# LoRA projection and memory FFN on one core: the first weight tile in four parts, earlier residual loads, another VectorE order at the seam, eight banks at the end

## The edit

Five things:

1. The first weight tile is loaded in four column parts of 256, interleaved with the first eight tiles of x; ScalarE and VectorE split part by part, TensorE waits for a part every two k. Its 16 low-rank matmuls move behind the tile's 24.
2. `load_r(0)` waits for the last tile but one instead of the last, and for the h stores of the last batch alone; the wait for all h stores stands ahead of `load_r(16)`. For that `r_h` and `o_st` trade places over the old weight slots.
3. At the end of the main stage VectorE makes the last h tile (`finish`) ahead of the row sums of the one before (`add_sums`).
4. The copy and split of the last batch's early query come after the normalisation, turns and z of the same step, the split one step later.
5. In the tail, tiles 6 and 7 of batch 6 and all of batch 7 use eight PSUM banks instead of four, with the waits to match.

```diff
-        r_h = at(at_wsp + 8 * K, "r_h", [P, 4, S])
-        o_st = at(at_wsp + 16 * K, "o_st", [P, 4, S])
+        o_st = at(at_wsp + 8 * K, "o_st", [P, 4, S])
+        r_h = at(at_wsp + 16 * K, "r_h", [P, 4, S])
...
+            if b == NB - 2 and o in (6, 7):
+                return u_ps[o - 6]
...
-            return (q_ps, aux_bank, u_ps[2], u_ps[3])[o % 4]
+            return (s_ps, wz_ps, aux_bank, u_ps[3], u_ps[0], u_ps[1], u_ps[2], q_ps)[o % 8]
...
                 if n == 0:
-                    sp.wait_ge(main_done, TILES)
-                    sp.wait_ge(wl_ready, TILES)
-                    stored(NPAIR - 1)
+                    sp.wait_ge(main_done, TILES - 1)
+                    stored(h_index(NPAIR - 1, M5, HT - 1) + 1)
+                if n == KT:
+                    stored(4 * HT * NPAIR)
...
             sp.dma_start(ids_sb[:], ids).then_inc(ids_in, 16)
+            load_first(0)
             load_x11(0)
-            load_t(0)
             load_x11(1)
+            load_first(1)
             load_x11(2)
+            load_x11(3)
+            load_first(2)
+            load_x11(4)
+            load_first(3)
+            for k in range(5, HT):
+                load_x11(k)
             sp.wait_ge(ids_in, 16)
             load_a(0)
-            for k in range(3, HT):
-                load_x11(k)
             load_t(1)
...
-                    if k == 4 and c == 1:
-                        query_sum(EARLY)
-                    if k == 5 and c == 1:
-                        query_lo(EARLY)
...
+                    if k == 4 and c == 1:
+                        query_sum(EARLY)
+                    if k == 6 and c == 1:
+                        query_lo(EARLY)
...
+            finish(TILES - 1)
             add_sums(TILES - 2)
-            finish(TILES - 1)
             split_wu_lo(7)
...
-                    if k == 0:
+                    if g == 0 and k % 2 == 0 and k < 6:
+                        pe.wait_ge(first_lo, k // 2 + 1)
+                    if k == (6 if g == 0 else 0):
                         pe.wait_ge(wl_ready, g + 1)
...
-                    if o == 0 and q in (M1, M2, M7, M4):
+                    if o == 0 and g > 0 and q in (M1, M2, M7, M4):
                         lora_a_step(p, q, k)
...
+                if g == 0:
+                    for k in range(HT):
+                        lora_a_step(0, M1, k)
...
+                elif b == NB - 2 and o in (6, 7):
+                    pe.wait_ge(wtl_ready, (NB - 1) * TT + o - 3)
+                elif b == NB - 2 and o == 8:
+                    pe.wait_ge(last6_ready, 5)
...
-                elif o < 2:
-                    pe.wait_ge(last6_ready, BY_DVE - (o == 1))
-                elif o < 4:
-                    pe.wait_ge(ev_ready, KT - BY_DVE - (o == 3))
-                else:
-                    pe.wait_ge(last7_ready, o - 3)
+                elif o in (2, 4, 5, 7):
+                    pe.wait_ge(last6_ready, {2: 6, 4: 7, 5: 8, 7: 9}[o])
+                elif o in (3, 6):
+                    pe.wait_ge(ev_ready, {3: 6, 6: 7}[o])
+                elif o >= 8:
+                    pe.wait_ge(last7_ready, o - 7)
```

More of the change, by code:

```diff
@@ L324, in bass_adaln_ffn @@
         pool6_ready = sem("pool6_ready")
+        first_in = [sem(f"first_in{i}") for i in range(3)]
+        first_hi = sem("first_hi")
+        first_lo = sem("first_lo")
         gated_act = sem("gated_act")
@@ L617, in load_t, with load_first @@
                 sp.dma_start(t_res[:, o, :], w[o, :, 0:WT]).then_inc(t_moved[o], 16)
+            def load_first(j):
+                f = slice(j * WT // 4, (j + 1) * WT // 4)
+                if j < 3:
+                    sp.dma_start(t_res[:, 0, f], w[0, :, f]).then_inc(first_in[j], 16)
+                else:
+                    sp.dma_start(t_res[:, 0, f], w[0, :, f]).then_inc(t_moved[0], 16)
             def load_x11(k):
@@ L628, in load_h, with stored @@
                 if k == 0 and c % 2 == 0:
-                    stored(c // 2)
+                    stored(4 * HT * (c // 2 + 1))
                 sp.dma_start(hraw[:, m % 4, :], h_dram[c, k]).then_inc(hr_in[m % 4], 16)
-            def stored(p):
-                done = 4 * HT * (p + 1)
+            def stored(done):
                 for i in range(NST):
@@ L1029, in h_hi, with first_w_hi @@
                 to_hi(h_sp[m % 4][:, 0, :], hraw[:, m % 4, :]).then_inc(hh_ready, 1)
+            def first_w_hi(j):
+                f = slice(j * WT // 4, (j + 1) * WT // 4)
+                if j < 3:
+                    act.wait_ge(first_in[j], 16)
+                    to_hi(wsp[:, 0, 0, f], t_res[:, 0, f]).then_inc(first_hi, 1)
+                else:
+                    act.wait_ge(t_moved[0], 16)
+                    to_hi(wsp[:, 0, 0, f], t_res[:, 0, f]).then_inc(wh_ready, 1)
             act.wait_ge(consts, 1)
@@ L1033, in _ @@
             split_x_hi(0, M1, 0)
-            split_w_hi(0)
+            first_w_hi(0)
             split_x_hi(0, M1, 1)
             split_x_hi(0, M1, 2)
+            first_w_hi(1)
+            split_x_hi(0, M1, 3)
+            split_x_hi(0, M1, 4)
+            first_w_hi(2)
+            split_x_hi(0, M1, 5)
+            first_w_hi(3)
+            split_x_hi(0, M1, 6)
+            split_x_hi(0, M1, 7)
             act.wait_ge(consts, 3)
             split_a_hi(0)
-            for k in range(3, HT):
-                split_x_hi(0, M1, k)
             split_w_hi(1)
@@ L1211, in _ @@
                         sigmoid_learned(b)
-                    if k == 4 and c == 1:
-                        query_copy(EARLY)
-                    if k == 5 and c == 1:
-                        query_hi(EARLY)
                     if k in MASK_AT:
@@ L1227, in _ @@
                         z_hi(b, Z_AT[k])
+                    if k == 4 and c == 1:
+                        query_copy(EARLY)
+                    if k == 6 and c == 1:
+                        query_hi(EARLY)
                 if step > 0:
@@ L1402, in h_lo, with first_w_lo @@
                 lo(h_sp[m % 4][:, 1, :], hraw[:, m % 4, :], h_sp[m % 4][:, 0, :]).then_inc(hl_ready, 1)
+            def first_w_lo(j):
+                f = slice(j * WT // 4, (j + 1) * WT // 4)
+                if j < 3:
+                    dve.wait_ge(first_hi, j + 1)
+                    lo(wsp[:, 0, 1, f], t_res[:, 0, f], wsp[:, 0, 0, f]).then_inc(first_lo, 1)
+                else:
+                    dve.wait_ge(wh_ready, 1)
+                    lo(wsp[:, 0, 1, f], t_res[:, 0, f], wsp[:, 0, 0, f]).then_inc(wl_ready, 1)
             split_x_lo(0, M1, 0)
-            split_w_lo(0)
+            first_w_lo(0)
             split_x_lo(0, M1, 1)
             split_x_lo(0, M1, 2)
+            first_w_lo(1)
+            split_x_lo(0, M1, 3)
+            split_x_lo(0, M1, 4)
+            first_w_lo(2)
+            split_x_lo(0, M1, 5)
+            first_w_lo(3)
+            split_x_lo(0, M1, 6)
+            split_x_lo(0, M1, 7)
             split_a_lo(0)
-            for k in range(3, HT):
-                split_x_lo(0, M1, k)
             split_w_lo(1)
```

## The program it belongs to

```
h   = x @ W.T + base_bias + lora(x)                 # W 2048 x 2048, rank 16, adapter chosen by batch
q   = h @ Wq.T                                      # 64 wide
sel = top 8 of 512 slots by (q Wr.T)(keys Wr.T).T/sqrt(48) + log_rel
a   = softmax over sel of q.keys/sqrt(64) + log_rel
aux = (a @ values) @ Wvd.T @ Wvu.T                  # back to 2048 through 128
u   = clip(0.5*norm_log_var(h) + 2.5*sigmoid(gelu(h @ Wu1.T + bu1) @ Wu2.T + bu2), 0, 5)
g   = sigmoid(gate_w1*clip((u-0.5)/1.5, 0, 1) + gate_bias), zero below 0.05
out = x + h + g * aux
```

## The kernel as it stood

| | |
|---|---|
| median of 3 runs | 1962.99 us (1960.79 to 1964.92) |
| profiled execution: its own time, its span | 1958.85 us, 1957.1 us |
| TensorE busy in the span | 1924.3 us, 98% |
| VectorE, ScalarE busy | 1250.9 us (64%), 693.6 us (35%) |
| granted TensorE clock, mean | 0.996 |
| TensorE busy, 0 to 20 us | 11.68 us |
| TensorE busy, 100 to 200 us | 90.29 us; its longest wait, for a VectorE part of x, is 7.0 us |
| TensorE busy, 200 to 1300 us | all but about nothing idle |
| TensorE busy, 1376 to 1396 us | 17.54 us |
| TensorE busy, 1915 to 1957 us | 35.74 us |
| share of the DMA engines busy, 15 to 20, 20 to 25, 35 to 40, 60 to 100 us | 0.93, 1.04, 1.01, 0.89 |
| L1360 VectorE `sums`, mean of one | 1388 ns |
| L1257 VectorE `h_sp<-hraw,h_sp`, mean of one | 833 ns |

### Profiler output for the unedited kernel

The page is one execution under the profiler, slowest core; times in us unless marked ns, Lnnn a source line. Parts: engine busy times, 40 slices in busy tenths (PEclk is TensorE's granted clock), DMA queues, the critical chain, the costliest instruction groups (busy, mean ns, idle before and its releaser), DMA issues.

```text
span 1957.1 us, 24741 instructions
## 1 busy us (share of the span) xinstructions
PE 1924.3 (98%) x8618; PEld 1567.3 (80%) x8618; DVE 1250.9 (64%) x1639; ACT 693.6 (35%) x1059; POOL 407.1 (21%) x275
## 2 busy tenths in 40 slices
PE   8998999999999999999999999999999999999998
PEld 6776888888888888888888887778788888888886
DVE  5686587455468736546863644677566677676676
ACT  3332334333233433323333322345443233233332
POOL 2210132030023202002320200220343332332332
PEclk9998999999999999999999999999999999999999
DMA  8867677551367745146774424666888776777797
GB/s 289 287 241 243 219 243 231 160 178 58 133 207 234 230 150 170 65 148 211 231 226 143 164 90 169 227 219 213 284 270 273 249 237 226 242 236 234 239 359 285
DMA packets 196353, 416.56 MB, mean 213 GB/s; under 512 B 26820, under 2 KB 27844, under 8 KB 196102
## 3 DMA queue, kind: packets, MB, share of 16 engines
q1 hardware_dynamic: 150726, 325.83, 50.8%
q10 hardware_dynamic: 45504, 89.15, 12.0%
HBM read 317.37 MB, written 97.52 MB: 212 GB/s over the span
## 4 chain that ended last, share of the span: by engine, by line
PE 88%; issue 4%; DVE 3%; DMA 2%; ACT 1%; POOL 1%; SPq 1%; ACTq 0%; DVEq 0%; POOLq 0%
PE bank L1781 18%; PE bank L1782 18%; PE bank L1783 18%; PE bank L1817 6%; PE bank L1818 6%; PE bank L1819 6%; PE bank L1929 1%; PE bank L1931 1%; PE bank L1930 1%; PE bank L1709 1%; PE bank L1721 1%; PE bank L1722 1%; PE bank L1835 1%; PE bank L1834 1%; PE bank L1898 1%
## 5 line engine op out<-in xcount | busy, mean ns | idle before, releaser
L1781 PE MATMUL bank<-xop,wsp 128*128 128x512 f32 x1792 | 708.7, 395 | 19.7 <-DVE wsp L1257 10.7
L1782 PE MATMUL bank<-xop,wsp 128*128 128x512 f32 x1792 | 700.5, 391 | 0.0
L1783 PE MATMUL bank<-xop,wsp 128*128 128x512 f32 x1792 | 699.5, 390 | 0.0
L1781 PEld LDWEIGHTS bank<-xop,wsp 128*128 128x128 f32 x1792 | 337.5, 188 | 104.8 <-DVE xop L1257 11.1
L1782 PEld LDWEIGHTS bank<-xop,wsp 128*128 128x128 f32 x1792 | 337.7, 188 | 73.8 <-issue 3.8
L1783 PEld LDWEIGHTS bank<-xop,wsp 128*128 128x128 f32 x1792 | 337.3, 188 | 71.9
L868 ACT ACTIVATE wsp<-wraw 128x1024 fp32r<-128x1024 f32 x184 | 195.0, 1060 | 527.1 <-PE bank L1783 498.3
L1257 DVE TENSOR_TENSOR wsp<-wraw,wsp 128x1024 fp32r<-128x1024 f32 x184 | 232.2, 1262 | 192.7 <-ACT wsp L868 192.2
L850 POOL TENSOR_TENSOR r_h<-r_h,r_x 128x512 f32<-128x512 f32 x128 | 176.7, 1381 | 365.9 <-DMA r_h<-h_dram 325.2
L1817 PE MATMUL bank<-h_sp,wu 128*128 128x512 f32 x512 | 201.3, 393 | 2.1 <-DVE stage L1346 2.0
L1818 PE MATMUL bank<-h_sp,wu 128*128 128x512 f32 x512 | 200.4, 391 | 0.0
(11 more groups left out here) (172 smaller groups left out, 1950.7 us busy)
## 6 DMA issues: line engine op xcount, KB each, us to landing
xraw<-in_x SPq DMA_DIRECT2D x248, 256.0 KB, 4.1
wraw<-in_w SPq DMA_DIRECT2D x123, 512.0 KB, 3.8
wraw<-t_dram SPq DMA_DIRECT2D x88, 512.0 KB, 3.6
h_dram<-stage ACTq DMA_DIRECT2D x128, 256.0 KB, 2.7
hraw<-h_dram SPq DMA_DIRECT2D x128, 256.0 KB, 4.1
r_x<-in_x SPq DMA_DIRECT2D x128, 256.0 KB, 4.3
r_h<-h_dram SPq DMA_DIRECT2D x128, 256.0 KB, 3.5
out<-o_st ACTq DMA_DIRECT2D x96, 256.0 KB, 3.9
```

What stands on the lines that cost most here:

```text
L1781: pe.matmul(ps, wsp[:, slot, 0, f], x_hi(i), start=(k == 0), stop=False)
L1782: pe.matmul(ps, wsp[:, slot, 0, f], x_lo(i), start=False, stop=False)
L1783: last = pe.matmul(ps, wsp[:, slot, 1, f], x_hi(i), start=False, stop=(k == HT - 1))
```

## On the chip

The edit hardly moved the run time (-0.40%).

The changed kernel takes 1954.43 us in the median of six runs (1951.89 to 1956.98), the kernel before 1962.64 us (1959.47 to 1964.92): a ratio of 0.9960, 95% interval 0.9946 to 0.9973, or 7.9 us less (5.3 to 10.6). The profiled execution of the changed kernel took 1953.85 us, its span is 1952.1 us.

A forecast was written before the change was run, and what follows sets the result against it. TensorE, busy 98% of the span, was taken to bound the kernel; start 1.3, seam 5.5, early query 0.7 and tail 1.5 us sum to 9.0 us, from 1963.0 to 1954.0 us, range 1949.5 to 1958.5.

The forecast's parts named there:

- Seam: Between the two stages: waits of 2.0 and 2.5 us and 1.6 us of low clock go; 5.5 of 6.1 us counted.
- the 0.6 us that I had kept back: Between the two stages: VectorE's remaining queue holds TensorE for under 1 us, so 5.5 of 6.1 us were counted.
- Early query: Last batch's early query: TensorE's wait of 0.7 us for the normalised tile goes, counted as 0.7 us.
- Start: First weight tile: first matmul 1.8 us earlier, 0.6 us more from low-rank weights; about half of 2.4 us returns as waits.
- 1.3 us kept: Kernel's beginning: of 2.4 us gained at the first weight tile, 1.3 us remains after later waits for data.
- Tail: Kernel's end: batch 7 begins without waiting for its banks; waits of 0.2 and 0.87 us with restarts give 1.5 us.
- all of it moves the end: Kernel's end: VectorE's 16 additions (10.90 us) keep pace with TensorE, so the full 1.5 us shortens the kernel.

## Looking back

### Why the prediction was right, and where its steps missed

**What the time came from.** The kernel became 7.9 us faster (ratio 0.9960, interval 0.9946 to 0.9973), nearly all of it at the seam between its two stages. There TensorE, busy 98% of the time, had waited 2.0 us for the last h tile and 2.5 us for the operand of the early query; in the changed kernel 0.2 us is left of the two. With only the earlier residual loads and the last h tile ahead of the row sums, it took 0.9966 of the time before (0.9952 to 0.9979), 6.7 us less: 1954.19 us. With the moved query and the eight banks added to these two it took 1954.06 us, so those two bring nothing that the runs can tell apart. I forecast 9.0 us and 1954.0 us; 1954.43 us was measured. That it came out this close is in part luck, because errors of opposite sign cancelled: the terms for the start (1.3 us) and the tail (1.5 us) were too large, what the seam and the steps behind it gave (forecast 5.5 and 0.7 us, measured 6.2 and 1.3) was larger.

**Seam: the mechanism was right, its size was 0.7 us too small.** I forecast that the waits of 2.0 and 2.5 us would go, and with the first the slowness of the eight matmuls behind it, which ran at the lower clock (0.43 instead of 0.23 us apart), and counted 5.5 us. From the first Wu1 matmul to the first of the early query the trace went from 12.90 to 6.74 us, 6.2 us less: VectorE's queue holds TensorE for 0.21 us and not for the 0.6 us that I had kept back. Alone, the earlier loads shorten this stretch by 2.4 us and the reordered h tile by 3.1 us. The two waits are nearly separate terms: with the loads alone the first stayed at 2.0 us; with the h tile alone the second grew from 2.5 to 2.9 us, since TensorE came to it early.

**Early query: 0.7 us forecast; the steps behind the seam gave 1.3 us, but from another part of the change.** I forecast that moving its copy and split behind the attention work would remove a wait of 0.7 us. The rest of the second stage took 537.3 us, 1.3 us less than before. But with the loads alone it took 537.0 us, without any move of the query; in the three profiles without the earlier loads it took 538.6, 539.7 and 538.5 us, in the five with them 537.0 to 538.0 us. So about 1.3 us of the gain goes with the earlier loads, and the move of the query has no effect that these profiles can tell apart. TensorE's waits between 1382 and 1925 us say the same: 1.8 us in all before, 0.6 us in the changed kernel, and 0.4 us with the loads alone, where the wait of 0.7 us for the normalised tile was gone although the query had not moved. Why these waits go with the earlier loads was not followed further.

**Start: the step that failed is "1.3 us kept".** From the first weight tile loaded and split in four parts I reckoned TensorE 2.4 us ahead after the first tile, and half of that lost later. It was ahead: with this part alone the second tile began at 18.15 us, in the kernel before at 20.73 us, 2.6 us ahead. Then it waited 3.5 us for the eighth weight tile and went on at 54.43 us; in the four profiles with the old start in which it waited there, it went on at 54.25 to 54.94 us. All of the head start was gone. With the part alone the ratio was 0.9999 (0.9987 to 1.0010); with all but this part the time was 1954.06 us against 1954.43. By the timed runs its worth is nil within some 2.5 us. What sets the pace in the first 50 us is a chain through SyncE's queue: a weight tile's load, its split, VectorE's sum that frees the buffer, and the next load, in which each issue takes 0.33 us and up. With this part alone the eighth tile's split began at 51.97 us, in the five profiles with the old start at 50.68 to 52.47 us: the chain did not start earlier with TensorE. In the profiled execution of the changed kernel the split began at 53.66 us, which came out as a wait of 4.67 us, with the clock at 0.50 of full behind it. The three additional loads of the first tile stand ahead of the second tile's load, which left at 9.28 us instead of 7.85; that they make the eighth tile later is not shown, as it was not later with the part alone. When the six small loads of biases and gate weights were moved behind the eighth weight tile's load, the third tile's load left 2.9 us earlier, its split began 3.8 us earlier, the eighth's 4.1 us earlier, the wait was 1.0 us, and the kernel took 1951.39 us, 3.0 us less than the whole change by the medians, with intervals that overlap (0.9935 to 0.9964, 0.9946 to 0.9973). The Trainium skill, Perfetto Trace Analysis, DMA Optimizations, says that splitting DMAs into smaller chunks may let some of them start sooner, and that the whole task may complete sooner by it if the DMA engines are generally idle. The trace agrees with the first: the first matmul came 1.2 us sooner. The engines were not idle (their share was 1.00 in the changed kernel at 5 to 10 us and 1.04 at 20 to 25 us) and the gain did not last, which fits the second; that the one caused the other is not shown, for with the six small loads moved they were as full (1.02 and 1.01) and the tiles came earlier.

**Tail: the step that failed is "all of it moves the end".** I forecast 1.5 us from eight banks instead of four, because VectorE's 16 additions keep pace with TensorE. They do (10.89 us without a gap), and from the last Wu1 group to the last output tile's matmuls it is 29.1 us instead of 30.7. But the stores did not keep up. They ran at 383 GB/s with the DMA engines' share at 1.02 to 1.04, were still at 381 GB/s in the 3 us behind the last matmul, and from the last output tile's first matmul to the end it is 6.8 us instead of 5.8. The prediction had left the stores out, and the rows of the kernel before had them: 382 GB/s at a share of 1.02 from 1945.1 to 1948.1 us. Over all profiles the time from the last Wu1 group to the end is 34.9 to 36.6 us (mean 35.9) in the five with the old tail and 34.7 to 36.0 us (mean 35.5) in the three with the new: some 0.3 us, less than its scatter. That the backlog of stores takes the gain back is read from the trace; no run took stores away. The Trainium skill, Perfetto Trace Analysis, Roofline, says that a single active core can draw more than 358 GB/s but is bounded by its 16 DMA engines at about 435 GB/s. The trace shows 383 GB/s with the engines' share at 1.02, above the first figure and 12% below the second.

**Scatter.** The two profiled executions differ by 5.0 us, the medians by 8.2 us. The first stage explains most of it: in five kernels whose start is that of before, the first Wu1 matmul came at 1369.05, 1370.15, 1371.35, 1371.96 and 1372.18 us. Between 50 and 200 us the granted clock was at its lower level for 10.2 us in the first two of these executions and for 13.7 us in the other three, and 3.4 us more at half the clock is 1.7 us of matmuls; the rest goes with TensorE's waits in the first 200 us, which add up to 20.3 us in the first and 22.7 us in the last. The kernel before happened to be profiled at the low end, and the changed one at 1372.12 us with 13.7 us at the lower clock. The 3.07 us between the two traces is therefore no measure of the first part: had it been one, that part alone would have come out at a ratio of 1.0016, and 0.9999 (0.9987 to 1.0010) was measured.

### What to carry to other kernels

When an engine is behind a chain of loads, an earlier start of its own only lengthens its next wait for that chain: look for the next wait and for what issues its load before counting a head start. Where two waits stand one behind the other on the bounding engine, remove both; one alone gave 2.4 or 3.1 us of the stretch here, both together 6.2; with the first alone removed the second grew by 0.4 us. At the end of a kernel check the store rate as well: here the DMA engines were full (1.02), and 1.6 us won by TensorE left 0.6 us at the end in the two traces, and 0.3 us in the mean of all.

### What was not expected of the hardware

In the first 60 us the order of SyncE's issues mattered more than the bytes. Six loads of 0.5 to 8 KB, 3 us of issue time, held a weight tile's load back by 2.9 us. At 10 to 15 us the DMA engines moved 195 GB/s with a share of 0.76 in the changed kernel, and 317 GB/s with 0.98 once the six loads stood later.

The first 180 us scatter by 3.1 us between executions of kernels with the same start, of which 1.7 us is one stretch of 3.4 us more at the lower clock, while the stretches behind them repeat closely: 6.7 us at the seam in all three profiles with both parts and the small loads in their old place.
